# Delta-rule attention slots: values projected by channel with their taps on VectorE, SiLU on ScalarE, and a new order of the slot

## The chip, the cores and the metric

The kernel runs on 1 core of one Trainium2 chip. The metric is device time in microseconds (us) of one execution. Time before: median 5835.81 us of 3 runs (5833.74 to 5838.77).

## The reference, cut to what matters

Four stages run one after the other: a delta-rule attention, a mixture of experts, a windowed attention, and a last block. The change lies wholly in the first one:

```python
qkvz = x @ W_in                    # x is 8192 x 128 after a layernorm, W_in 128 x 4096
q, k, v, z = jnp.split(qkvz, 4, axis=-1)
# a causal convolution of 4 taps along the sequence, each of the 3072 channels of q, k, v by itself
qkv = jax.nn.silu(conv(concat(q, k, v), conv_w))
q = l2norm(q) * HD ** (-0.5); k = l2norm(k); g = -A * softplus(a + dt_bias); beta = sigmoid(b)
def step(S, inp):                  # 16 heads of 64, one step per token, S is 64 x 64 per head
    S = S * exp(gt)
    S = S + kt (x) ((vt - kt @ S) * bt)
    return S, qt @ S
y = norm_w * rmsnorm(y) * silu(z); out = y @ W_o
```

## The kernel before, in words

Everything of this change is in `delta_attention`. The 8192 tokens are 64 tiles of 128 tokens; a tile holds 64 tokens of each of two sequences. A loop of 8 turns is written out for 8 **slots**, one per tile, and a slot works on three tiles at once: it builds the triangular inverse for tile t in six levels, it solves with the inverse of the tile before, and it projects keys and queries for tile t + 1. A sequence has 256 tokens, so 4 slots: in the first slot of four nothing is carried (`goes_on(t)` is false, a **starting slot**, 2 of 8), in the others a state S is carried (a **carrying slot**, 6 of 8).

The order of work is written out by hand on every engine. There is no scheduler: each engine runs its own list in order, and semaphores join the lists. PSUM banks are handed over in three rings whose order of names is fixed: `proj` (2 banks, projections), `to_act` (4 banks, emptied by ScalarE) and `to_dve` (**2 banks**, emptied by VectorE). To fill a bank of a ring TensorE waits until the bank that many places back is emptied; a step that fills both banks of `to_dve` at once (`products`, `state`, `from_state`) waits until everything before it in that ring is emptied.

The steps of a slot, with the lines of the profile:

- `taps` (L942): a projection and its convolution at once, four float32 matmuls 128x512 with weights already multiplied by the tap (`wc`). k0, k1, v0, v1 are such chunks of 512 channels; v1's taps are spread between the level steps, partly as halves of 256 columns. `gate_tap` (L969) is one such matmul for z0, z1.
- `query_chunks` (L952): the queries are projected with channels on the partitions, 128x134, and their taps are applied by GpSimd (`convolve`, L1414 and L1419), two chunks per call.
- levels: `join_a` (L1049) multiplies, VectorE masks the result (L1650, at the last level L1655), `join_t` and `join_tt` (L1061, L1068) multiply again, ScalarE copies (L1332).
- solving steps r1 to r4 and o (L1097, L1087), each followed by `correct` on VectorE (L1604 to L1610).
- `state` (L1128) and `from_state` (L1142): S is updated; "ks" and "qs" are keys and queries times S. They are emptied at L1689 and L1699, and v loses ks at L1692.
- `products` (L1010): keys by keys and queries, emptied by `product` (L1577) with the decays `ex`.
- SiLU: ScalarE makes a tanh of the bank (L1248), VectorE computes (1 + tanh) times the bank (L1521). For the queries this is L1261 and L1532, and ScalarE copies the result into `kqT` (L1306, L1307).
- `project_out` (L991), `query_squares` (L962), `sum_squares_o` (L1549), `odd_columns` (L1597), `norm_o` on GpSimd (L1445 to L1447), `turn_heads` (L979, eight transposes).

## Time and profile before

| | |
|---|---|
| median of 3 runs | 5835.81 us |
| the profiled execution: its own time | 5841.28 us |
| its span, first to last instruction | 5838.3 us |
| TensorE busy in the span | 5122.9 us (88%) |
| VectorE, ScalarE, GpSimd busy | 3577.0, 2858.5, 2679.6 us |
| mean granted TensorE clock | 0.936 of full |
| from the first slot to the last | about 180 to 3386 us |

Durations of single instructions overlap at their ends, so the time that a group takes on its engine is read from its own start to the start of the next group. A row of the timeline has the start, the duration, the engine, the line, what is written and read, how many instructions were merged, and in brackets the idle time before it and what ended that. A float32 matmul of the program is two instructions in the trace where its moving operand is 128 rows deep, so "x8" of L942 is four taps.

### The profile page before, as it was taken

The numbers are of one execution on the slowest core, as the hardware profiler recorded it, in microseconds if no ns is written. First come the engines' busy times: TensorE is split into PE (matmuls) and PEld (weight loads), VectorE is DVE, ScalarE is ACT, GpSimd is POOL, SyncE is SP. The second block draws the span as 40 slices with busy tenths as digits, with TensorE's granted clock in tenths as the row PEclk, the third lists the DMA queues.
The fourth block names the chain that finished last, engine by engine and source line by source line (L and its number), as shares of the span: only waits on it lengthen the run. The fifth ranks groups of instructions, "written<-read, shape, count | busy, mean of one in ns | idle before, by whom it ended". The sixth has DMA issues, their size and how long they took to land. (4 is left out here: it accounts for less than half of the span.)

```text
span 5838.3 us, 206335 instructions
## 1 busy us (share of the span) xinstructions
PE 5122.9 (88%) x78381; PEld 3860.2 (66%) x78382; DVE 3577.0 (61%) x7018; ACT 2858.5 (49%) x5746; POOL 2679.6 (46%) x3029
## 2 busy tenths in 40 slices
PE   4899999999999999999999966779997899996696
PEld 3666666666776666666666755656665666665596
DVE  6666666666666666666666665454445666666544
ACT  1555555555555555555555511523333445443275
POOL 5666666666666666666666632410001100004653
PEclk9999999999999999999999977989999899996598
DMA  4000000000000000000000012210000000001124
GB/s 115 21 25 22 25 25 26 25 25 26 25 25 26 25 24 24 25 26 25 24 24 25 25 38 50 67 27 0 0 0 2 1 0 0 0 0 50 50 69 132
DMA packets 126316, 167.38 MB, mean 29 GB/s; under 512 B 33016, under 2 KB 110880, under 8 KB 123052
## 3 DMA queue, kind: packets, MB, share of 16 engines
q1 hardware_dynamic: 94924, 123.07, 7.1%
q0 software_dynamic: 14080, 26.64, 1.4%
q10 hardware_dynamic: 16640, 8.39, 0.7%
q8 instruction: 460, 7.54, 0.5%
q14 instruction: 212, 1.74, 0.1%
HBM read 118.84 MB, written 105.69 MB: 38 GB/s over the span
## 5 line engine op out<-in xcount | busy, mean ns | idle before, releaser
L942 PE MATMUL bank<-wc,shifted 128*128 128x512 f32 (+1 forms) x2344 | 1073.4, 579 | 11.5 <-issue 8.2
L942 PEld LDWEIGHTS bank<-wc,shifted 128*128 128x128 f32 x2344 | 411.2, 197 | 298.8 <-issue 285.9
L1332 ACT ACTIVATE TT<-bank 128x512 bf16<-128x512 f32 x640 | 367.7, 594 | 361.3 <-PE bank L1068 248.1
L1419 POOL TENSOR_TENSOR qa<-qa,qt 128x512 f32<-128x512 f32 x390 | 487.6, 1271 | 34.8 <-POOL qt L1414 34.8
L1097 PE MATMUL bank<-X,kqe 64*64 64x64 f32 x12480 | 447.2, 221 | 41.5 <-DVE rb L1604 19.5
L1414 POOL TENSOR_TENSOR qt<-qp,cq 128x256 f32<-128x256 f32 x780 | 459.4, 620 | 23.2 <-POOL qa L1419 23.2
L1097 PEld LDWEIGHTS bank<-X,kqe 64*64 64x64 f32 x12480 | 399.6, 134 | 87.9 <-issue 78.1
L1650 DVE TENSOR_TENSOR yb<-bank,masks 128x512 bf16<-128x512 f32 x512 | 352.0, 687 | 163.7 <-PE bank L1049 163.7
L1332 ACT ACTIVATE T<-bank 128x512 bf16<-128x512 f32 x512 | 287.2, 595 | 252.2 <-PE bank L1061 250.3
L3315 DVE TENSOR_REDUCE mxp_full<-bank_full 128x2 f32<-128x512 f32 x524 | 325.7, 685 | 112.6 <-PE bank_full L3064 112.6
L1806 POOL IOTA ids_l1m<- 128x128 int32 x1 | 0.2, 245 | 764.1 <-ACTq L146 764.1
L1049 PEld LDWEIGHTS bank<-T,mTb 128*128 128x128 bf16 x5120 | 202.6, 97 | 211.5 <-ACT T L1332 81.0
L1441 POOL TENSOR_TENSOR z<-z,o_rows 128x1024 f32<-128x1024 f32 x66 | 155.8, 2361 | 390.8 <-DVE z L1521 390.8
L1455 POOL TENSOR_SCALAR_AFFINE_SELECT kqe<-kqe 128x512 f32<-128x512 f32 x260 | 171.5, 660 | 328.0 <-DVE kqe L1577 298.8
L3233 ACT ACTIVATE pr_full<-bank_full 128x512 f32<-128x512 f32 x516 | 266.4, 603 | 97.5 <-PE bank_full L3093 97.5
L2826 POOL MEMSET ob<- 128x128 f32 x1 | 0.2, 204 | 656.3 <-POOLq L2939 656.3
L1049 PE MATMUL bank<-T,mTb 128*128 128x64 bf16 x5120 | 258.9, 194 | 48.0 <-ACT T L1332 48.0
L1604 DVE TENSOR_TENSOR rb<-v,bank 128x512 bf16<-128x512 f32 x260 | 178.3, 686 | 116.7 <-PE bank L1097 116.7
L1248 ACT ACTIVATE th<-bank 128x512 f32<-128x512 f32 x391 | 232.6, 595 | 25.1 <-PE bank L942 12.6
L3312 DVE TENSOR_REDUCE mxp_win<-bank_win 128x4 f32<-128x508 f32 x264 | 163.0, 682 | 110.3 <-PE bank_win L3055 110.3
L1414 POOL TENSOR_TENSOR qa<-qp,cq 128x256 f32<-128x256 f32 x260 | 153.6, 622 | 162.3 <-DVE TT L1592 158.7
L1592 DVE TENSOR_TENSOR TT<-mTb,mask 64x1024 bf16<-64x1024 bf16 x130 | 101.4, 780 | 204.3 <-ACT mTb L1297 202.3
(545 smaller groups left out, 12813.5 us busy)
## 6 DMA issues: line engine op xcount, KB each, us to landing
sent_l0f<-blank_l0f SPq DMA_DIRECT2D x64, 528.0 KB
sent_l1m<-blank_l1m SPq DMA_DIRECT2D x64, 528.0 KB
xin<-sent_l1m SPq DMA_DIRECT2D x139, 66.0 KB
taken_l1m<-back_l1m SPq DMA_DIRECT2D x16, 512.0 KB, 8.6
xin<-sent_l0f SPq DMA_DIRECT2D x75, 66.0 KB, 1.9
x_sb<-in_L_attn_x_dram SPq DMA_DIRECT2D x32, 128.0 KB, 2.8
cw_stage<-in_L_attn_conv_w_dram SPq DMA_DIRECT2D x4, 1024.0 KB, 6.2
x_rows<-x_sb ACTq DMA_DIRECT2D x8, 512.0 KB, 11.9
```

Of the source, the lines that this page charges most:

```text
L942: mm = pe.matmul(bk[:, cols], src[:, j, :], w["wc"][:, j, at * 512 + cols.start:at * 512 + cols.stop], start=(j == 0), stop=(j == TAPS - 1 ...
L1049: mm = pe.matmul(bk[:, i * HALF:(i + 1) * HALF], mTb[:, hh, :], left(T[:, hh, :], l), start=True, stop=True)
L1097: mm = pe.matmul(bk[of(s), i * D0:(i + 1) * D0], a[of(s), hh, :], X[of(s), hh, :], start=True, stop=True)
L1248: nc.scalar.activation(th[:, n % 2, :], proj.banks[n % 2][:, :], ACT.Tanh, scale=1.0 if ch[0] == "v" else 0.5).then_inc(th_ready.sem, 1)
L1332: nc.scalar.activation(dst, bk[:, :].rearrange("p (h a u) -> p h a u", h=8, u=1 << l), ACT.Copy).then_inc(actb.done.sem, 1)
L1414: ins = pool.tensor_tensor((qt if n else qa)[:, H, of(s)], qp[:, H, at:at + BS], tap, ALU.mult)
L1419: ins = pool.tensor_tensor(qa[:, H, :], qa[:, H, :], qt[:, H, :], ALU.add)
L1455: pool.affine_select(out=v, in_=v, compare_op=ALU.not_equal, fill=1.0, base=-s * BS, pattern=[[0, HALF_H], [-1, BS]], channel_multiplier=1 ...
L1604: ins = dve.tensor_tensor(rb[:, hs, :], v2[:, hs, :], bk, ALU.subtract)
L1650: dve.tensor_tensor(group(yb, G), bk[:, :].rearrange("p (a n) -> p a n", n=HALF), c["masks"][:, l, :].unsqueeze(1).to_broadcast([P, 8, HAL ...
L3233: nc.scalar.activation(pr[0:KEYS, u % 2, i, :], bk[0:KEYS, :], ACT.Exp, scale=SCALE).then_inc(st.done.sem, 1)
L3315: dve.tensor_reduce(mxp[:, 2 * first:2 * first + 2, at], bk[:, :].rearrange("p (s k) -> p s k", s=2), AX, ALU.max).then_inc(sc.done.sem, 1)
```

## The change

- The **values** leave `taps`. They are projected like the queries, with channels on the partitions (`value_chunks`, eight matmuls 128x134, two chunks at level 1 and two at level 2). ScalarE copies them out and makes the last tap by a scaled copy (`value_rows`: per bank one copy and two scaled copies 128x128). VectorE adds the other three taps in place (`value_taps`: 24 instructions 128x128 per slot, two SBUF inputs and a pointer scalar): 12 behind `sum_squares_o`, 4 ahead of the third product, 8 behind the fourth. In the next slot TensorE turns the result back (`turn_v`, eight transposes at level 1).
- **SiLU** is one activation of ScalarE (`silu`, `silu_q`) in place of tanh and a VectorE instruction; `kqT` exists twice, the queries are convolved straight into it, and the two copies into it go.
- **Order**: z0 and z1 are projected at the start of the slot, each in one piece; r2 comes behind level 1's transposes and value chunks; r3 and r4 move to levels 2 and 3, o behind level 3; the state update to level 4, with the decays and the first key chunk k0 behind it; the keys are turned at level 5. qs comes behind the first `products` and the first two query chunks, k1 is halved around the second `products`, `query_squares` goes near the end. VectorE scales the keys at level 2, and GpSimd makes their reciprocal roots in the middle of its convolution. The next rows are turned at level 3. `mTb` and `kqT` have two buffers.
- `delta_weights` makes the tap weights of the keys alone, in two parts rather than four; wv and the value taps cv are loaded beside wq and cq.

The diff, cut to its core:

```diff
+    QP = [f"qp.{i}" for i in range(PAIRS // 2)]
+    VP = [f"vp.{i}" for i in range(PAIRS // 2)]
+    VP_AT = {1: VP[0:2], 2: VP[2:4]}
+    TAIL = ["y.0", "y.1"]
+    EX = ["ex.0", "ex.1"]
+    KT = ["k.0", "k.1"]
...
+            if l == 3:
...
+            def turn_v(b, f, half):
+                if half == 0:
+                    pe.wait_ge(va_taps.sem, va_taps.at(b, V_TAPS * (f + 1)))
+                bk = proj.fill(pe, b, f"v{half}")
+                for i in range(4):
+                    mm = pe.transpose(bk[:, i * P:(i + 1) * P], va[:, half * 4 + i, :], c["ident"][:, :])
+                mm.then_inc(proj.full.sem, 1)
+            def query_chunks(b, i):
...
                 query_chunks(b, 0)
                 query_chunks(b, 1)
+                if goes_on(t):
+                    from_state(b, t, 1, "qs")
+                taps(b, src, "k1", 0, 2)
+                products(b, t, 1)
                 turn_y(b, t)
-                products(b, 1)
+                taps(b, src, "k1", 2, 2)
                 query_chunks(b, 2)
                 query_chunks(b, 3)
-                taps(b, shifted[1 - t % 2], "v0", 0, 2)
+                query_squares(b, t + 1)
                 project_out(b, t)
             def level_zero(b, t, G):
...
-                    taps(b, shifted[t % 2], "v0", 2, 2)
+                    gate_tap(b, "z0")
                     level_zero(b, t, 0)
                     level_zero(b, t, 1)
                     solve(b, t, "x", 0)
                     solve(b, t, "x", 1)
-                    taps(b, shifted[t % 2], "v1", 0, 2)
+                    gate_tap(b, "z1")
                     for l in range(1, LEVELS):
-                        step = f"r{l}" if l < 5 else "o"
                         for G in range(2):
-                            if l == 2 and G == 1:
-                                taps(b, shifted[t % 2], "v1", 3, 1, 0)
                             join_a(b, t, l, G)
                             if l > 1:
                                 join_tt(b, t, l - 1, G)
-                            if l == 1 and G == 1:
-                                taps(b, shifted[t % 2], "v1", 2, 1, 0)
-                            if step:
-                                solve(b, t, step, G)
-                            if l == 4:
-                                gate_tap(b, f"z{G}", 0 if G == 1 else None)
+                            if l in STEPS_AT:
+                                solve(b, t, STEPS_AT[l], G)
+                        if l == 4 and goes_on(t):
+                            state(b, t)
                         if l == LEVELS - 1:
-                            actb.was_done(pe, b, t, "h")
-                            taps(b, shifted[t % 2], "k0", 0, 4)
-                            if goes_on(t):
-                                state(b, t)
+                            turn_k(b, t)
                         for G in range(2):
                             if l < LEVELS - 1:
                                 join_t(b, t, l, G)
                             else:
                                 join_last(b, t, G)
-                        if l <= 2:
-                            taps(b, shifted[t % 2], "v1", l + 1, 1, 1)
+                        if l == 1:
+                            turn_v(b, t, 0)
+                            turn_v(b, t, 1)
+                        if l in VP_AT:
+                            value_chunks(b, 2 * l - 2)
+                            value_chunks(b, 2 * l - 1)
+                        if l == 3:
+                            turn_h(b, t + 2, "h")
+                        for step in {1: ["r2"], 3: ["o"]}.get(l, []):
+                            solve(b, t, step, 0)
+                            solve(b, t, step, 1)
                         if l == 4:
-                            turn_h(b, t + 2, "h")
-                            gate_tap(b, "z1", 1)
-                    query_squares(b, t + 1)
-                    decay(b, t, 0)
-                    decay(b, t, 1)
+                            decay(b, t, 0)
+                            decay(b, t, 1)
+                            actb.was_done(pe, b, t, "h")
+                            taps(b, shifted[t % 2], "k0", 0, 4)
                     if goes_on(t):
                         from_state(b, t, 0, "ks")
-                        taps(b, shifted[t % 2], "k1", 0, 2)
-                        from_state(b, t, 1, "qs")
                     decayed(b, t)
             b, t = turns - 1, U
-            taps(b, shifted[0], "v0", 2, 2)
...
+            def silu(b, ch, dst):
+                bk = proj.empty(act, b, ch)
+                half = int(ch[1]) * 8
+                nc.scalar.activation(dst[:, half:half + 8, :].rearrange("p h d -> p (h d)"), bk[:, :], ACT.Silu
+                                     ).then_inc(proj.done.sem, 1)
             def query_rows(b, i):
                 bk = actb.empty(act, b, f"qp.{i}")
...
+                bk = actb.empty(act, b, f"vp.{i}")
+                own = bk[:, :].rearrange("p (a n) -> p a n", a=2)[:, :, 0:NB * (LEAD + BS)]
+                nc.scalar.activation(vp[:, 2 * i:2 * i + 2, :], own, ACT.Copy)
+                for two in range(2):
+                    ch = 2 * i + two
+                    ins = nc.scalar.activation(by_seq(va[:, ch, :]),
+                                               own[:, two, :].rearrange("p (s n) -> p s n", s=NB)[:, :, LEAD:],
+                                               ACT.Copy, scale=w["cv"][:, ch, LEAD:TAPS])
+                ins.then_inc(actb.done.sem, 1)
...
                     right_side(b, t)
                     squares_k(b, t)
-                    tanh_of(b, "v0")
+                    silu(b, "z0", z2)
+                    silu(b, "z1", z2)
                     for l in range(1, LEVELS):
                         if l < LEVELS - 1:
...
+                        if l == 1:
+                            proj.was_full(act, b, t, "v1")
+                        if l in VP_AT:
+                            value_rows(b, 2 * l - 2)
+                            value_rows(b, 2 * l - 1)
+                        if l == 3:
+                            h_to_sbuf(b, t + 2, "h")
+                            dveb.was_done(act, b, t, "r3.1")
+                            silu(b, "v0", v2)
+                            silu(b, "v1", v2)
                         if l == 4:
-                            tanh_of(b, "z0")
-                            h_to_sbuf(b, t + 2, "h")
+                            decays(b, t)
+                        if l == 5:
+                            squares_o(b, t)
+                            silu_q(b, t + 1)
+                            keys_turned(b, t)
                         for G in range(2):
...
                     lone_wait(pool, tt_ready.sem, tt_ready.at(b, NB * (t + 1)), pool_passed)
-                    convolve(b, t + 1)
-                    rsqrt_k(b, t + 1)
...
+            def value_taps(b, f, half, j):
+                for ch in range(4 * half, 4 * half + 4):
+                    n = V_TAPS * f + 4 * (TAPS - 1) * half + 4 * j + ch % 4
+                    if j:
+                        dve.wait_ge(va_taps.sem, va_taps.at(b, n - 3))
+                    own = by_seq(va[:, ch, :])
+                    tap = vp[:, ch, :].rearrange("p (s n) -> p s n", s=NB)[:, :, j:j + BS]
+                    dve.scalar_tensor_tensor(own, tap, w["cv"][:, ch, j:j + 1], own, ALU.mult, ALU.add
+                                             ).then_inc(va_taps.sem, 1)
...
-                product(2)
-                product(3)
+                if t >= 0:
+                    value_taps(b, t + 1, 1, 0)
+                product(b, t, 2)
+                product(b, t, 3)
+                if t >= 0:
+                    value_taps(b, t + 1, 1, 1)
+                    value_taps(b, t + 1, 1, 2)
...
+                            correct(b, t, "r2", 0)
+                            correct(b, t, "r2", 1)
+                        if l == 2:
+                            scale_k(b, t)
                         if l == 3:
...
-                            bk = dveb.empty(dve, b, f"qs.{half}")
-                            dve.tensor_tensor(o[:, hs, :], bk[:, :].rearrange("p (a n) -> p a n", n=D0),
-                                              gate("eg", E)[:, hs, :], ALU.mult).then_inc(dveb.done.sem, 1)
+                    sum_squares_o(b, t)
+                    actb.was_done(dve, b, t, VP[3])
+                    for j in range(TAPS - 1):
+                        value_taps(b, t + 1, 0, j)
+                    actb.was_full(dve, b, t, f"tt.{LEVELS - 2}.1")
+                    odd_columns()
                     decayed(b, t)
```

## Rows read from the trace of the kernel before

**Rows 1.** One line, L1561, instructions by line: the once-a-slot addition, its first and last start.

```profile
L1561 DVE TENSOR_TENSOR x_sb<-x_sb,bank x66: 268/270/287, 180.9 to 3386.2; 128x128 f32 x64, 128x128 f32<-128x128 f32 x2
```

**Rows 2.** Busy time by stretch, nearly all slots: us, then busy (instructions) per engine, clock.

```profile
170.00:3390.00 3220.00, 3033.92 (x51393) 2224.00 (x51391) 2127.87 (x3194) 1828.97 (x3284) 2054.23 (x2305) 0.98 0.08 25
```

**Rows 3.** Timeline of TensorE, a carrying slot from its first level step to the next.

```profile
2014.66 0.64 PE L1037 MATMUL bank<-identb,mTb 128*128 128x64 bf16 x16
...
2022.93 0.68 PE L942 MATMUL bank<-wc,shifted 128*128 128x256 f32 x2
2023.45 0.40 PE L1049 MATMUL bank<-T,mTb 128*128 128x64 bf16 x8
...
2030.30 0.41 PE L1049 MATMUL bank<-T,mTb 128*128 128x64 bf16 x8 [0.46 <-ACT T L1332]
...
2048.22 2.97 PE L942 MATMUL bank<-wc,shifted 128*128 128x512 f32 x4
2051.12 1.16 PE L1142 MATMUL bank<-S,kqT 64*64 64x64 f32 x64
2052.21 1.09 PE L979 MATMUL bank<-ident,k 128*128 128x128 f32 x8
...
2055.27 1.10 PE L1010 MATMUL bank<-kqT 64*64 64x128 f32 x32 [0.24 <-ACT kqT L1307]
2056.30 1.18 PE L952 MATMUL bank<-hT,wq 128*128 128x134 f32 x8
2057.32 1.04 PE L979 MATMUL bank<-ident,z 128*128 128x128 f32 x8
...
2060.34 1.88 PE L942 MATMUL bank<-wc,shifted 128*128 128x512 f32 x4
2062.05 1.95 PE L991 MATMUL bank<-wo,X 128*128 128x128 f32 x16
...
2065.56 0.64 PE L1037 MATMUL bank<-identb,mTb 128*128 128x64 bf16 x16
```

**Rows 4.** Timeline of TensorE, the two ends of a starting slot.

```profile
2167.39 0.64 PE L1037 MATMUL bank<-identb,mTb 128*128 128x64 bf16 x16
...
2213.93 0.46 PE L1037 MATMUL bank<-identb,mTb 128*128 128x64 bf16 x10
```

**Rows 5.** Timeline of VectorE around the carried state, same carrying slot.

```profile
2040.52 0.74 DVE L1597 COPY T<-identb 128x1024 bf16<-128x1024 bf16 x1
...
2047.41 1.22 DVE L1549 TENSOR_REDUCE ss<-sqT 128x16 f32<-128x1024 f32 x1
2048.54 1.28 DVE L1689 TENSOR_TENSOR X<-bank,gate_eg_all 128x512 f32<-128x512 f32 x2
2049.86 1.23 DVE L1692 TENSOR_TENSOR v<-v,X 128x1024 f32<-128x1024 f32 x1
```

**Rows 6.** Small VectorE instructions, groups by line: busy us, mean ns.

```profile
L3345 DVE TENSOR_TENSOR x_sb<-x_sb,bank_full 128x128 f32 x64 | 18.5, 288 | 8.7
L2757 DVE TENSOR_SCALAR y<-bank5t,xin 128x128 f32<-128x128 f32 x136 | 47.7, 351 | 65.0 <-PE bank5t L2703 64.6 <-issue 0.4
```

**Rows 7.** Timeline of GpSimd, same carrying slot.

```profile
2022.49 2.36 POOL L1414 TENSOR_TENSOR qt<-qp,cq 128x256 f32<-128x256 f32 x4 [0.18 <-POOL qa L1419]
...
2033.16 2.93 POOL L1428 TENSOR_TENSOR rs<-rs,halves 128x16 f32<-128x16 f32 x1 [0.18 <-POOL rs L1427]
```

**Rows 8.** Timeline of ScalarE, a table load ahead of the slots, and the squares.

```profile
101.54 1.28 ACT L498 ACT_TABLE_LOAD   x1
...
2046.19 1.06 ACT L1282 ACTIVATE sqT<-o_rows 128x1024 f32<-128x1024 f32 x1 [1.33 <-PE bank L962]
```

**Rows 9.** Busy time by stretch, around the qs step (columns as in rows 2).

```profile
2048.20:2051.10 2.90, 2.90 (x8) 1.11 (x4) 2.85 (x4) 0.50 (x2) 2.63 (x3) 0.65 0.02 4
```

**Rows 10.** One line, L1446 of GpSimd: durations ns min/median/max over all slots.

```profile
L1446 POOL TENSOR_TENSOR fs<-fs,rs x66: 216/220/1085, 167.8 to 3375.0; 128x16 f32<-128x16 f32 x66
```

**Rows 11.** Timeline of GpSimd, the same line in the carrying slot of rows 3.

```profile
2050.12 1.04 POOL L1446 TENSOR_TENSOR fs<-fs,rs 128x16 f32<-128x16 f32 x1 [0.18 <-POOL fs L1445]
```

More of the change, by code:

```diff
@@ L681, in __init__, with first @@
         self.all = ahead + [n for s in slots for n in s] + behind
+    def first(self, name):
+        return self.all[:self.ahead].index(name) + 1
     def at(self, t, name):
@@ L1133, in from_state @@
             def from_state(b, t, a, name):
[L1135 to L1137 removed]
+                banks = dveb.fill(pe, b, f"{name}.0", dveb.uses.at(t, "s.1"), banks=2)
                 pe.sem_inc(pe_passed, 1)
@@ L1150, in _ @@
                 query_chunks(0, i)
+            for i in range(PAIRS // 2):
+                value_chunks(0, i)
             for ch in KK:
@@ L1337, in _ @@
                 query_rows(0, i)
+            for i in range(PAIRS // 2):
+                value_rows(0, i)
             for ch in KK:
-                tanh_of(0, ch)
+                silu(0, ch, k2)
             squares_k(0, -1)
             h_to_sbuf(0, 1, "h1", kept=False)
-            tanh_q(0, 0)
-            squares_q(0, 0)
             act.wait_ge(zeroed, 2)
             squares_o(0, -1)
+            decays(0, -1)
+            silu_q(0, 0)
+            act.wait_ge(none_before, 1)
+            keys_turned(0, -1)
             decayed(0, -1)
-            act.wait_ge(none_before, 1)
             with act.Fori(0, turns) as b:
@@ L1561, in add_out, with product @@
                 dve.tensor_tensor(x, x, bk[:, 0:P].unsqueeze(1), ALU.add).then_inc(dveb.done.sem, 1)
+            def product(b, t, i):
+                hb, two = divmod(i, 2)
+                own = slice(hb * HALF_H + two, (hb + 1) * HALF_H, 2)
+                if two == 0:
+                    actb.was_done(dve, b, t, f"ex.{hb}")
+                bk = dveb.empty(dve, b, f"kq.{i}")
+                e2 = ex[:, own, :].unsqueeze(2).to_broadcast([P, 4, 2, BS])
+                dve.tensor_tensor(kqe[1 - t % 2][:, own, :, :], bk[:, :].rearrange("p (h a n) -> p h a n", h=4, a=2),
+                                  e2, ALU.mult).then_inc(dveb.done.sem, 1)
@@ new lines, in past_output @@
+            def past_output(b, t):
+                E = bass.ds(b * U + t, 1)
+                dve.wait_ge(oz_ready.sem, oz_ready.at(b, tail(t)))
+                dve.wait_ge(sq_o.sem, sq_o.at(b, tail(t)))
+                for half in range(2):
+                    hs = slice(half, None, 2)
+                    bk = dveb.empty(dve, b, f"qs.{half}")
+                    dve.tensor_tensor(o[:, hs, :], bk[:, :].rearrange("p (a n) -> p a n", n=D0),
+                                      gate("eg", E)[:, hs, :], ALU.mult).then_inc(dveb.done.sem, 1)
@@ L1627, in _ @@
             dve.wait_ge(zeroed, 2)
-            for ch in KK:
-                silu(0, ch, k2)
+            dve.wait_ge(actb.done.sem, actb.done.at(0, 1 + len(QP) + len(VP)))
+            for half in range(2):
+                for j in range(TAPS - 1):
+                    value_taps(0, 0, half, j)
             sum_squares_k(0, 0)
-            silu_q(0, 0)
-            squares_by_token(0, 0)
             scale_k(0, -1)
@@ new lines, in _ @@
+                        if l == 4:
+                            if goes_on(t):
+                                dve.wait_ge(S_ready.sem, S_ready.at(b, carried(t - 1)))
+                                for s in range(NB):
+                                    bk = dveb.empty(dve, b, f"s.{s}")
+                                    dve.tensor_tensor(S[:, s, :, :], S[:, s, :, :],
+                                                      bk[:, :].rearrange("p (k n) -> p k n", n=D0),
+                                                      ALU.add).then_inc(dveb.done.sem, 1)
```

344 lines of the change are left out of this document (137 added, 207 removed).

## The prediction

> **What bounds the kernel now.** I read the busy times by stretch first. From 170 to 3390 us TensorE is busy for 3034 of 3220 us, VectorE 2128, ScalarE 1829, GpSimd 2054 [rows 2]: the attention is bound by TensorE's list, with waits of 6% at most visible. The once-a-slot addition gives the length of a slot: (3386.2 - 180.9) / 65 = 49.31 us [rows 1]. The timeline of TensorE gives the two kinds of slot: the carrying slot shown takes 2065.56 - 2014.66 = 50.90 us [rows 3], the starting slot 2213.93 - 2167.39 = 46.54 [rows 4]. With 6 and 2 of 8, the mean carrying slot is (8 x 49.31 - 2 x 46.54) / 6 = 50.2 us. In the slot of rows 3 TensorE's own work is 45.4 us; 3.7 us are short waits for masks and copies, most of them 0.2 to 0.5 us as the one at 2030.30 [rows 3], and 1.8 us are lost to the clock: the four instructions at 2048.22 take 2.90 us to the next start where the same four at 2060.34 take 1.71 [rows 3], and the granted clock of that stretch is 0.65 [rows 9], so part of it ran at 1.2 instead of 2.4 GHz, though TensorE had been busy ahead of it. Over all slots the clock is 0.98 [rows 2], about 1 us per slot.
>
> **What TensorE saves.** Removed per slot: v0 and the first half of v1, three groups of four instructions at 1.71 us (2062.05 - 2060.34), and four half-groups at 0.52 us (2023.45 - 2022.93) [rows 3]. With the starts between other kinds of matmul this is 7.5 us. Added: eight projections 128x134, of which query_chunks does four in 2057.32 - 2056.30 = 1.02 us, so 2.0 us; and eight transposes, 0.96 us as for z (an estimate from the row's 1.04 us less the overlap) [rows 3]. Net 7.5 - 3.0 = 4.5 us less per slot. If TensorE's work were all, that would be 64 x 4.5 = 288 us.
>
> **What VectorE gets.** Eight tanh products of 128x512 go, about 0.6 us apart: 4.8 us less. 24 taps come. No row shows one (two SBUF inputs and a pointer). The nearest: an addition 128x128 of 288 ns, and a 128x128 instruction with a pointer scalar of 351 ns [rows 6]. Neighbours overlap by about 0.09 us (the step from 2047.41 to 2048.54 is 1.13 against 1.22 [rows 5]), so a tap costs between 0.20 and 0.35 us; I take 0.26, because it has the pointer. 24 x 0.26 = 6.2 us: VectorE's total hardly moves and it is not the bound by its sum. Its order is what counts.
>
> **Where the taps lie.** In a carrying slot VectorE's list behind the ks banks is now: empty the two ks banks, subtract from v, sum_squares_o, 12 taps, odd_columns, and only then the products 0 and 1. TensorE's list is: ks, products (two banks), two query calls, qs. qs fills both banks of a two-bank ring, so it waits until the products 0 and 1 are emptied. From ks full to qs: 0.15 us to the first instruction, 1.32 for the pair (2049.86 - 2048.54), 1.13 for the subtraction, 1.13 for the sum [rows 5], 12 x 0.26 = 3.1 for the taps, 0.63 for the columns [rows 5], 1.3 for two products (as the pair at 2048.54), 0.1 back: 8.9 us. TensorE has products 1.03 and queries 1.02 to do meanwhile [rows 3]. It waits 8.9 - 2.05 = **6.8 us**, in one place or split between products and qs. In the kernel before, that stretch has k1, the turned keys and the rest of k1 in it, and waits 0.8 us. So this one order costs more than the matmuls save. The bounds: 6.1 us with taps of 0.20, 7.9 with 0.35.
>
> **Other waits.** Added: r2 fills the two-bank ring right ahead of a.2.0, about +0.7; level 1 has less filler ahead of t.1.1, +0.7; o.1 and then both masks are waited for ahead of state, +1.1; the scaled keys (1.13 us on VectorE) lie ahead of the level 3 masks, and their roots come later than that: GpSimd ends its second convolution step 2022.49 - 2014.66 = 7.8 us into the slot, then needs some 3.6 us (2.93 for the root [rows 7]), and it starts its slot about 1.5 us later than now because keep_q and the 1.9 us scaling of S come behind query_squares: +1.0. Gone: the waits that value_chunks and k0 now fill, -1.0 (the one at 2030.30 and its like), and -1.3 as r and o have the other work around them. Net +1.2; between 0 and +2.5, since each is a difference of two chains of equal length.
>
> **ScalarE.** The copies of the queries go (1.2 us), the value rows cost 4 x 0.9 = 3.6 us; in sum it stays far from the bound. The SiLU and the exponentials alternate, and the table load ahead of the slots takes 1.28 us [rows 8]; I count two in each slot. The first lies ahead of the decays, under k0 (3.5 us). The second lies between squares_o and silu_q: last level copy, squares 1.06 [rows 8], load 1.28, silu 0.65, turned keys 0.6, then products. In a carrying slot this ends before VectorE's list does, so it costs nothing; without that cover it would be 1.3 us. In a starting slot, with no ks, it is what ends last: TensorE waits about 3.6 us ahead of products, VectorE then keeps up. The Trainium skill, "ScalarE: Activation LUTs", section "What ACT_TABLE_LOAD costs", puts a switch at 2.66 us with the drain, and its section on table sets says to batch by set; this speaks against the order of this change. The row shows 1.28 us, with the next activation right behind it. By the page's figure starting slots would be 1.4 us longer, 16 x 1.4 = 22 us in all.
>
> **Starting slot.** 46.54 - 4.5 + 3.6 + 1.2, less 2.3 of two waits for the scaled z that it has now and that vanish behind the earlier order: 44.5; a second count, step by step, gave 45.7. I take 45.5, 1.0 less than before.
>
> **Moved at no cost.** The loads of decays on SP go out at qp.0, half a slot ahead of their use. Key weights: two parts fewer, two small loads more, ahead of the slots; GpSimd idles there for over 40 us, so nothing. The first tile gets 24 taps and a convolution behind the keys' roots: +5 us once; the last gets no v: -2.
>
> **Sum.** Carrying: 50.2 - 4.5 - 0.8 + 6.8 + 1.2 = 52.9 to 53.0 us, +2.8; 48 x 2.8 = +134. Starting: 16 x -1.0 = -16. Ends: +3. Together +121 on the profiled execution's own 5841.3: 5962; it stands 5.5 over the median of the runs, so **5957 us**, 2.1% slower. With the bounds of the taps (-34, +53), of the other waits (-58, +62) and of the clock, the case's own range is 5870 to 6050.
>
> **Rivals.**
> 1. *TensorE's sum decides (faster).* The 3.7 us of short waits and 1 us of clock loss sink into the one long wait, and none of my added ones shows. Carrying: 45.4 - 4.5 + 6.8 = 47.7, 2.5 less than 50.2; 48 x -2.5 - 16 x 2 = -152, so 5685 us; halfway is 5760. It decides from the point where the other waits and the clock together are under 2.5 us in a carrying slot. Against it: the level chains mask, multiply, copy are unchanged, and the long wait lies behind them, so it can't absorb them.
> 2. *The port (slower still).* L1446 takes 216 to 220 ns as a rule, and 1.04 us when it starts under the subtraction L1692 with its two SBUF inputs, till that ends at 2051.09 [rows 5, 10, 11]. If it holds the other way too, taps wait for GpSimd, which does its 2.93 us root right behind sum_squares_o, where the first 12 taps are: +2.9 us in carrying slots, 48 x 2.9 = 139: 6096 us. Against it: a root of 128x16 has little to read. The Trainium skill, "SBUF — State Buffer", section "Who interferes with whom", calls this an exclusive lock; by that rule the trace agrees for the one direction that rows 11 show.
> 3. *The clock (slower still).* Two long waits within some 8 us bring a stretch at 1.2 GHz into every carrying slot, as at 2048.22, where it costs 1.2 us: 48 x 1.2 = 58, twice that with two: 6015 to 6070.
> 4. *No difference.* Saving and wait cancel: other waits of -1.4 rather than +1.2.
>
> **Numbers.** A difference of 0.2% (12 us) is about what a measurement of this kernel tells from none. Chances: my forecast 0.60 (slower), rivals 2 and 3 together 0.17 (slower), rival 1 0.17 (faster), no difference 0.06. Slower 0.77, same 0.06, faster 0.17. The range reaches from near no change, which leaves out rival 1, to most of rivals 2 and 3: 5835 to 6085.
>
> **What would show it.** In the profile after: L942 at half its count; 24 instructions of value_taps per slot at 0.29 to 0.36 us; TensorE idle ahead of qs, released by VectorE's product, about 4 to 7 us in each carrying slot, and busy under 84% of the stretch; two table loads per slot; a starting slot of 45 to 46 us and a carrying one of 52 to 54. A carrying slot under 50 us, or no long wait ahead of qs or products, proves the main step wrong; taps far over 0.4 us mean the port; a clock under 0.95 in this stretch means rival 3.

## The result

The changed kernel takes 6016.92 us, median of 3 runs (6007.27 to 6020.54), against 5835.81 before: ratio 1.0306, 95% interval 1.0283 to 1.033, so 3.1% slower. The prediction was 5957 us, range 5835 to 6085. The profiled execution has a span of 6005.5 us.

First come the once-a-slot addition and the busy time over nearly all slots, which answer to [rows 1, 2]:

```profile
L1589 DVE TENSOR_TENSOR x_sb<-x_sb,bank x66: 286/288/290, 184.9 to 3564.4; 128x128 f32 x64, 128x128 f32<-128x128 f32 x2
170.00:3560.00 3390.00, 2824.19 (x51500) 2253.06 (x51492) 2262.83 (x4197) 2128.97 (x4053) 2136.18 (x2285) 0.93 0.07 24
```

By the prediction's count the mean slot is (3564.4 - 184.9) / 65 = 51.99 us, 2.7 more than before. That count takes in the short end behind the last slot, 29.8 us before and 26.6 after; the 64 slots alone have a mean of 49.62 us before and 52.39 after, 2.8 more. TensorE is busy for 83% of the stretch instead of 94%, and its mean granted clock has fallen from 0.98 to 0.93 (1.00 is 2.4 GHz, 0.50 is 1.2 GHz, below called the half clock). No other engine is near the length of the stretch.

TensorE's timeline over the later part of a carrying slot, which answers to [rows 3] (start, us to the end, line, operation; in brackets the idle time before it and what ended that):

```profile
2019.24 0.64 PE L1056 MATMUL bank<-identb,mTb 128*128 128x64 bf16 x16
...
2025.44 1.07 PE L966 MATMUL bank<-ident,va 128*128 128x128 f32 x8
2026.34 1.08 PE L954 MATMUL bank<-hT,wv 128*128 128x134 f32 x8
...
2048.87 1.16 PE L1158 MATMUL bank<-S,kqT 64*64 64x64 f32 x64
2052.35 1.10 PE L1026 MATMUL bank<-kqT 64*64 64x128 f32 x32 [2.32 <-ACT kqT L1240]
2053.38 1.18 PE L954 MATMUL bank<-hT,wq 128*128 128x134 f32 x8
2059.06 1.99 PE L1158 MATMUL bank<-S,kqT 64*64 64x64 f32 x64 [4.50 <-DVE kqe L1598]
2060.98 3.78 PE L944 MATMUL bank<-wc,shifted 128*128 128x512 f32 x4
2064.69 1.10 PE L1026 MATMUL bank<-kqT 64*64 64x128 f32 x32
...
2066.65 1.88 PE L944 MATMUL bank<-wc,shifted 128*128 128x512 f32 x4
2068.37 1.08 PE L954 MATMUL bank<-hT,wq 128*128 128x134 f32 x8
...
2073.71 0.64 PE L1056 MATMUL bank<-identb,mTb 128*128 128x64 bf16 x16
```

The slot takes 54.47 us. Two waits stand behind ks (L1158 at 2048.87): 2.32 us ahead of the products, 4.50 ahead of qs, 6.82 together. (In 25 of the 48 carrying slots the second wait is shorter, 2.9 to 4.0 us: there the half clock described next comes earlier, and the queries ahead of qs run longer.) Behind the second, qs takes 1.92 us to the next start where it took 1.09 before (2051.12 to 2052.21 in [rows 3]), and four tap matmuls take 3.71 where the same four take 1.72 at 2066.65. That is 2.8 us. The granted clock says why; this is the stretch by busy time (clock is the figure ahead of the last two):

```profile
2059.00:2064.70 5.70, 5.64 (x70) 3.01 (x71) 3.47 (x7) 1.26 (x2) 1.33 (x2) 0.50 0.01 3
2064.70:2070.00 5.30, 5.30 (x61) 4.17 (x60) 4.16 (x10) 1.95 (x5) 1.51 (x2) 1.00 0.00 0
```

TensorE ran at 1.2 GHz, then at 2.4 again. Over all slots the two waits come to this (waits of TensorE: us in all, times, longest):

```profile
PE bank L1158 <- DVE kqe L1598: 190.7, 48, 4.5
PE bank L1026 <- ACT kqT L1240: 164.3, 64, 3.3
```

VectorE's timeline, with one GpSimd instruction below it, shows what qs waits for, in the order that the prediction listed:

```profile
2050.19 1.29 DVE L1724 TENSOR_TENSOR X<-bank,gate_eg_all 128x512 f32<-128x512 f32 x2 [2.00 <-PE bank L1158]
2051.60 1.23 DVE L1728 TENSOR_TENSOR v<-v,X 128x1024 f32<-128x1024 f32 x1
2052.74 1.21 DVE L1577 TENSOR_REDUCE ss<-sqT 128x16 f32<-128x1024 f32 x1
2053.87 3.23 DVE L1556 SCALAR_TENSOR_TENSOR va<-vp,cv,va 128x128 f32<-128x128 f32 x12
2057.02 0.72 DVE L1637 COPY T<-identb 128x1024 bf16<-128x1024 bf16 x1
2057.64 1.27 DVE L1598 TENSOR_TENSOR kqe<-bank,ex 128x512 f32<-128x512 f32 x2
...
2055.26 3.06 POOL L1479 TENSOR_TENSOR fs<-fs,halves 128x16 f32<-128x16 f32 x1 [0.18 <-POOL fs L1478]
```

A tap costs 3.15 / 12 = 0.26 us here, with GpSimd's root beside it from 2055.26 on (3.06 us). Read from one start of level 0 to the next, carrying slots take 53.4 to 54.5 us, and 56.0 to 56.6 where the loop turns over; their mean is 54.4, against 50.7 before. Starting slots take 46.2 to 46.7 us, and one takes 44.6; their mean is 46.3, against 46.5 before. A starting slot:

```profile
1056.30 1.10 PE L1026 MATMUL bank<-kqT 64*64 64x128 f32 x32 [3.32 <-ACT kqT L1240]
1057.34 1.79 PE L954 MATMUL bank<-hT,wq 128*128 128x134 f32 x8
1058.91 3.00 PE L944 MATMUL bank<-wc,shifted 128*128 128x512 f32 x4
1061.85 1.10 PE L1026 MATMUL bank<-kqT 64*64 64x128 f32 x32
```

Here the wait ahead of the products is 3.32 us, and what follows ran in part at the half clock. The one starting slot of 44.6 us has the same wait and keeps the full clock (the first row below is its granted clock over the whole slot):

```profile
2283.96:2328.57 44.61, 38.65 (x656) 30.95 (x655) 31.81 (x60) 33.05 (x63) 32.94 (x35) 1.00 0.08 28
...
2315.68 1.10 PE L1026 MATMUL bank<-kqT 64*64 64x128 f32 x32 [3.32 <-ACT kqT L1240]
2316.72 1.18 PE L954 MATMUL bank<-hT,wq 128*128 128x134 f32 x8
2317.73 1.88 PE L944 MATMUL bank<-wc,shifted 128*128 128x512 f32 x4
2319.54 1.10 PE L1026 MATMUL bank<-kqT 64*64 64x128 f32 x32
```

The queries and k1 take 1.57 + 2.94 us to the next starts at the half clock and 1.01 + 1.81 without it. So the half clock costs this slot 1.7 us, and a wait of 3.32 us brings it in 15 of 16 starting slots, not in all. Before, no starting slot had it.

### The profile page after: what moved, and what is told of

It is laid out like the page before. It is cut to its first block and busy times, and to the rows that moved or that the text cites. A ratio compares the mean times of both kernels' runs of the same rounds, so it can differ in the third digit from the quotient of the medians.

```text
span 6005.5 us, 208872 instructions
## 1 busy us (share of the span) xinstructions
PE 4897.8 (82%) x78517; PEld 3878.7 (65%) x78518; DVE 3707.6 (62%) x8058; ACT 3165.9 (53%) x6527; POOL 2745.7 (46%) x3019
## 5 line engine op out<-in xcount | busy, mean ns | idle before, releaser
L944 PE MATMUL bank<-wc,shifted 128*128 128x512 f32 x1056 | 569.1, 678 | 2.6 <-ACT shifted L1252 2.6
L1449 POOL TENSOR_TENSOR kqT<-kqT,qt 128x512 f32<-128x512 f32 x390 | 501.8, 1309 | 34.8 <-POOL qt L1444 34.8
L1444 POOL TENSOR_TENSOR qt<-qp,cq 128x256 f32<-128x256 f32 x780 | 506.7, 681 | 11.8 <-POOL kqT L1449 11.8
L1556 DVE SCALAR_TENSOR_TENSOR va<-vp,cv,va 128x128 f32<-128x128 f32 x1560 | 488.2, 383 | 0.7 <-ACT va L1274 0.6
L944 PEld LDWEIGHTS bank<-wc,shifted 128*128 128x128 f32 x1056 | 217.0, 218 | 207.6 <-issue 190.2
L1026 PE MATMUL bank<-kqT 64*64 64x128 f32 x4160 | 157.7, 293 | 181.9 <-ACT kqT L1240 181.9
L1158 PE MATMUL bank<-S,kqT 64*64 64x64 f32 x6144 | 149.0, 265 | 190.7 <-DVE kqe L1598 190.7
L1240 ACT ACTIVATE X<-bank 128x512 f32<-128x512 f32 x262 | 142.3, 594 | 294.2 <-PE bank L992 202.1
L1026 PEld LDWEIGHTS bank<-kqT 64*64 64x64 f32 x4160 | 125.0, 142 | 260.3 <-issue 260.3
L1323 ACT ACTIVATE mTb<-kqe 64x512 bf16<-64x512 f32 x260 | 163.3, 628 | 232.9 <-POOL kqe L1487 228.2
```

The lines of the kernel that those rows point to most:

```text
L944: mm = pe.matmul(bk[:, :], src[:, j, :], w["wc"][:, j, at * 512:(at + 1) * 512], start=(j == 0), stop=(j == TAPS - 1))
L1026: mm = pe.matmul(bk[of(s), i * 2 * BS:(i + 1) * 2 * BS], kq[rows(two), pr, 0, of(s)], kq[rows(two), pr, :, of(s)], start=True, stop=True)
L1444: ins = pool.tensor_tensor((qt if n else qa)[:, H, of(s)], qp[:, H, at:at + BS], tap, ALU.mult)
L1449: ins = pool.tensor_tensor(qa[:, H, :], qa[:, H, :], qt[:, H, :], ALU.add)
L1556: dve.scalar_tensor_tensor(own, tap, w["cv"][:, ch, j:j + 1], own, ALU.mult, ALU.add).then_inc(va_taps.sem, 1)
```

## The experiments

The table has the medians of the kernels; the ratio is to the kernel before, run on the same chip. The last column counts the slots in which the granted clock falls at all, out of the 47 carrying and 16 starting slots between two starts of level 0.

| kernel | us | ratio (95%) | mean clock, 900 to 3000 us | slots with half clock, carrying and starting |
|---|---|---|---|---|
| before | 5835.8 | 1 | 0.98 | 29, 0 |
| changed | 6016.9 | 1.0306 (1.0283 to 1.033) | 0.93 | 47, 15 |
| taps behind the state | 5933.2 | 1.0152 (1.0134 to 1.017) | 0.97 | 34, 14 |
| k1 ahead of qs | 5943.3 | 1.0179 (1.0162 to 1.0195) | 0.96 | 47, 14 |
| one table set | 5989.5 | 1.0255 (1.024 to 1.027) | 0.95 | 47, 7 |
| reordered, first try | 5961.6 | 1.0203 (1.0184 to 1.0222) | 0.94 | 38, 15 |
| taps at ks | 5787.0 | 0.9915 (0.99 to 0.993) | 0.97 | 28, 16 |
| filler ahead of qs | 5969.0 | 1.0226 (1.0211 to 1.0242) | 0.98 | 27, 15 |
| reordered, second | 5688.4 | 0.9736 (0.9722 to 0.9749) | 1.00 | 6, 1 |
| k1 ahead of the products | 5680.6 | 0.9724 (0.9711 to 0.9737) | 0.99 | 24, 0 |
| k0's SiLU earlier | 5618.0 | 0.9618 (0.9605 to 0.9631) | 1.00 | 0, 0 |

**Taps behind the state.** The 12 taps leave the chain ahead of the products:

```diff
                                                       ALU.add).then_inc(dveb.done.sem, 1)
+                            actb.was_done(dve, b, t, VP[3])
+                            for j in range(TAPS - 1):
+                                value_taps(b, t + 1, 0, j)
...
                     sum_squares_o(b, t)
-                    actb.was_done(dve, b, t, VP[3])
-                    for j in range(TAPS - 1):
-                        value_taps(b, t + 1, 0, j)
```

> The changed kernel with one edit: VectorE does its first 12 taps between the state and the last masks, where the changed kernel leaves it idle for 3.4 us, instead of between the subtraction and the decayed products. My theory (VectorE's order sets the wait ahead of qs): the 3.15 us of these taps leave the chain ks, subtraction, sum, taps, columns, products, so the wait ahead of qs falls from 4.5 to about 1.4 us in a carrying slot. With it the half clock behind it should go (qs and k1 took 2.8 us more than at the full clock): 3.15 + 2.8 = 5.95 us less in 48 slots, 286 us, about 5731 us. If the clock falls there whatever VectorE does, only 3.15 x 48 = 151 us go: 5866. Starting slots stay at 46.3 us. Rival 2 (the port): taps do not keep their 0.26 us beside GpSimd's 2.4 us product and the last masks come late, which gives back 1 us or more: 5780 or above even with the full clock. If the wait is not VectorE's at all, no change: 6017.

Measured 5933: 84 us less, not 286. The wait ahead of qs fell to 2.08 us, but the taps made a new one. VectorE and, below, GpSimd in one slot of this kernel:

```profile
1999.44 7.20 DVE L1556 SCALAR_TENSOR_TENSOR va<-vp,cv,va 128x128 f32<-128x128 f32 x12
2006.57 1.27 DVE L1695 TENSOR_TENSOR last<-bank,masks 128x512 bf16<-128x512 f32 x2
...
1999.81 2.41 POOL L1473 TENSOR_TENSOR z<-z,o_rows 128x1024 f32<-128x1024 f32 x1
2002.19 1.95 POOL L1507 TENSOR_TENSOR kd<-k,gate_dec_all 128x1024 f32<-128x1024 f32 x1
```

The twelve taps, 3.15 us in the changed kernel, take 7.20 beside two large GpSimd products, 4.05 more, nearly the length of both (4.36); in a slot with the first product alone they take 5.55. The longest single tap is 2.45 us. So a tap that meets such a product waits until it ends, and the last masks and all behind them come late: TensorE waits 2.89 us ahead of the last level. Starting slots, expected at 46.3 us, rise to 47.0 in the mean. Rival 2's mechanism is real, at another place than it was put.

**k1 ahead of qs**, on TensorE alone:

```diff
                 query_chunks(b, 1)
+                taps(b, src, "k1", 0, 2)
                 if goes_on(t):
                     from_state(b, t, 1, "qs")
-                taps(b, src, "k1", 0, 2)
                 products(b, t, 1)
```

> The changed kernel with one edit on TensorE alone: the first two key taps k1 are issued ahead of qs instead of behind it. VectorE's order and its 12 taps stay, so qs can start no earlier than now. What is told apart is the wait from the clock. Theory: qs still waits for VectorE, but some 2.8 us instead of 4.5, and k1 is hidden in it. If the long wait is what brings the half clock, qs and all behind it run at the full clock: products 1 then come when VectorE has emptied qs, some 3.1 us sooner than now, 48 x 3.1 = 149 us, about 5868 us. If the clock still falls (two waits of 2.3 and 2.8 us are left), qs takes 1.9 us and the gain is 2.4 us: 48 x 2.4 = 115, about 5902. If the wait counted for nothing and only TensorE's sum decides, no change: 6017.

Measured 5943, slower than both figures expected, 5868 and 5902. The wait ahead of qs is 2.78 us as expected and 1.48 follows it, but the half clock does not go, it moves: it is in all 47 carrying slots, and in this one it comes behind qs.

```profile
1544.75 1.16 PE L1158 MATMUL bank<-S,kqT 64*64 64x64 f32 x64 [2.78 <-DVE kqe L1598]
1547.39 1.99 PE L1026 MATMUL bank<-kqT 64*64 64x128 f32 x32 [1.48 <-DVE o_rows L1608]
1549.31 1.97 PE L992 MATMUL bank<-ident,z 128*128 128x128 f32 x8
1551.07 3.14 PE L944 MATMUL bank<-wc,shifted 128*128 128x512 f32 x4
```

It thus does not take one wait of 4.5 us: 2.3, 2.8 and 1.5 us apart from each other bring it as well.

**One table set.** Every `ACT.Silu` becomes `ACT.Tanh`; no table load is left in the slots. The kernel leaves out the SiLU, so its output is not the reference's, and its time is compared alone.

> The changed kernel with every SiLU of this attention computed as a tanh, which lies in one table set with the exponentials, so that the two table loads per slot vanish; the SiLU is what this kernel leaves out, and its output is not the reference's. Theory: in a carrying slot VectorE's list ends last, so the products start 1.28 us sooner and qs starts as before: nothing. In a starting slot the wait ahead of the products falls from 3.3 to 2.0 us: 16 x 1.28 = 20 us, about 5997 us; if with it the clock stays whole behind the wait (the queries and k1 behind it now take 1.9 us more than at the full clock), 16 x 3.2 = 51 us: 5966. Rival: the loads are paid in every slot, 64 x 1.3 = 83 us: 5934. By the figure of the Trainium skill, ScalarE: Activation LUTs, section What ACT_TABLE_LOAD costs, a starting slot would win 2.7 us, 16 x 2.7 = 43 us: 5974. The other stages see other values, so the attention's own stretch is what is compared.

Measured 5989, 27 us less. In a carrying slot the products come earlier, but qs then waits 5.24 us instead of 4.50: nothing gained (mean 54.5 us against 54.4). A starting slot takes 44.6 us in the mean instead of 46.3, 16 x 1.7 = 27 us, which is the whole gain. Its wait ahead of the products falls from 3.32 to 1.90 us. Nine of 16 starting slots now keep the full clock and take 44.1 to 44.3 us, and there 0.79 us of the 1.42 comes back as a wait ahead of products 1; the changed kernel's one starting slot at the full clock takes 44.6. So the loads cost where the prediction put them, but the loads themselves are worth 0.3 to 0.5 us of a starting slot, and the rest is clock.

**Reordered, first try.** The taps as in the first run; squares of o, their sum and the odd columns ahead of ks; the exponentials behind the turned keys:

```diff
                         if l == 4:
-                            decays(b, t)
-                        if l == 5:
                             squares_o(b, t)
                             silu_q(b, t + 1)
+                        if l == 5:
                             keys_turned(b, t)
...
+                    decays(b, t)
                     decayed(b, t)
```

> The changed kernel with its order mended at four places, same work: the first 12 taps between the state and the last masks; the squares of o, their sum and the odd columns ahead of ks; the SiLU of the queries right behind the transposed level 4 copies; the exponentials (and their table load) behind the turned keys and the last level's copies instead of at level 4. Theory: the wait ahead of qs falls from 4.5 to about 0.5 us, that ahead of the products from 2.3 to about 1.5 (the two ks banks must be empty), the half clock goes (2.8 us): a carrying slot of about 47 us instead of 54. A starting slot loses its 3.3 us wait and 1.9 us of half clock: 41 us. Sum: 6017 - 48 x 7.5 - 16 x 5.2 = 5574 us, faster than the kernel before (5836) and near what rival 1 of the prediction gave for TensorE's sum alone. Rival: other engines take over as the bound (GpSimd's convolution ends only 24.5 us into the slot, the exponentials reach VectorE late), then half of this: about 5800. If neither the order nor the loads count, 6017.

Measured 5962 against 5574 expected and 5800 for the rival, a clear miss. VectorE's taps meet up to three GpSimd products; a starting slot reads:

```profile
1033.07 8.55 DVE L1556 SCALAR_TENSOR_TENSOR va<-vp,cv,va 128x128 f32<-128x128 f32 x12
1041.55 1.27 DVE L1695 TENSOR_TENSOR last<-bank,masks 128x512 bf16<-128x512 f32 x2
```

TensorE waits 3.25 us there, half clock follows, and ScalarE's load ahead of k0 now delays the next slot by 0.9 us.

**Taps at ks.** The same 12 taps where GpSimd multiplies nothing, 8 ahead of ks and 4 behind product 1:

```diff
                 product(b, t, 1)
+                if t >= 0:
+                    value_taps(b, t + 1, 0, TAPS - 2)
                 if goes_on(t):
...
+                    actb.was_done(dve, b, t, VP[3])
+                    for j in range(TAPS - 2):
+                        value_taps(b, t + 1, 0, j)
                     if goes_on(t):
```

> The changed kernel with VectorE's first 12 taps split and moved to where GpSimd multiplies nothing: 8 of them behind the last masks, ahead of ks (VectorE is idle there for 2.0 us and GpSimd's product for kd has just ended), 4 behind the decayed product 1, where VectorE waits for qs. In the run with the taps behind the state the same 12 took 5.55, 7.20 or 8.55 us beside one, two or three large GpSimd products, against 3.15 us in the changed kernel beside GpSimd's root. Theory (the port): here they keep 0.26 us each; ks is emptied some 0.1 us later, the rest of the chain is 3.15 us shorter, the wait ahead of qs 1.4 us. 3.15 us less in 48 slots is 151 us (5866); with the clock whole behind it, 2.8 us more: 5731. As the two waits left (2.3 and 1.4 us) are still there, I expect between these, about 5800 us. Rival (taps are slow wherever they lie beside other instructions of VectorE, or the wait is another engine's): no better than the kernel with the taps behind the state, 5933.

Measured 5787, about 5800 expected, and 0.8% faster than the kernel before, with the interval clear of 1. One move of VectorE's work is worth 230 us, 3.15 x 48 = 151 of it by count; most of the rest is clock, which now stays whole in 19 carrying slots:

```profile
1530.41 2.18 DVE L1556 SCALAR_TENSOR_TENSOR va<-vp,cv,va 128x128 f32<-128x128 f32 x8
1532.50 1.28 DVE L1729 TENSOR_TENSOR X<-bank,gate_eg_all 128x512 f32<-128x512 f32 x2
```

The wait ahead of qs is 1.37 us. Apart from the slots where the loop turns over, 37 of 40 carrying slots last 48.8 to 49.2 us. The starting slots all have the half clock behind their wait of 3.32 us, and are no shorter than in the changed kernel (mean 46.9 us).

**Filler.** Work that the kernel does not need, in the place of the wait:

```diff
+                if goes_on(t):
+                    bk = proj.fill(pe, b, "k1")
+                    for n in range(3):
+                        pe.matmul(bk[:, :], src[:, 0, :], w["wc"][:, 0, 512:1024], start=True, stop=True)
+                    # the two taps of k1, then qs
```

> The changed kernel with more work for TensorE: in the carrying slots the first two key taps k1 go ahead of qs, and ahead of them the first of these taps is done three times more (its result is written over), 2.6 us that the kernel does not need. So TensorE is busy where it waited 4.5 us, and qs starts no earlier. Compared with the kernel that only has k1 ahead of qs (5943 us), this has 48 x 2.6 = 123 us more of matmuls and the same work otherwise. Theory (idle time brings the half clock): qs and what follows run at the full clock, a carrying slot takes 54.5 - 2.8 - 1.7 + 1.5 = 51.5 us, about 5871 us: more work, less time. If idle time is not what brings it, the clock still falls and the time is no less than 5943; if TensorE's sum decided, it would be about 6017 + 123 = 6140.

Measured 5969: more work than in the kernel with k1 ahead of qs, and 26 us slower instead of 72 faster. The theory is half borne out. Twenty of 47 carrying slots keep the full clock, where none did with k1 ahead of qs, and those not at a turn of the loop take 51.6 to 51.9 us, as expected (51.5). In the others the half clock came with the wait ahead of the products, which was still there, and hit the filler (six matmuls in 3.52 us in the slot read instead of 2.57), so that such a slot takes 52.7 to 53.1 us. Less idle time keeps the clock more often, but a filler of 2.6 us costs as much as it gives back; whether filling all waits would keep it in every slot is not told by this run.

**Reordered, second.** The taps as at ks, the squares of o and the queries' SiLU at level 4, the exponentials behind the turned keys, k0's SiLU where ScalarE idles:

```diff
+                    value_taps(b, t + 1, 0, TAPS - 2)
+                    odd_columns()
...
                 squares_q(b, t + 1)
+                silu(b, "k0", k2)
                 to_bf16(0)
...
                             keys_turned(b, t)
+                            decays(b, t)
```

> The same work as the changed kernel, the order mended on the grounds of the runs so far. VectorE: the squares' sum of o behind the state; 8 taps behind the last masks, 4 taps and the odd columns behind the decayed product 1. ScalarE: squares of o and the SiLU of the queries at level 4, exponentials (with their table load) behind the turned keys, the SiLU of k0 (with its load) behind the squares of the queries, where ScalarE idles. Theory: ahead of the products only the emptying of ks is left (about 1.1 us), ahead of qs about 0.6 us, no half clock or little of it: a carrying slot of about 47.5 us, a starting one of about 42: 6017 - 48 x 6.4 - 16 x 4.4 = 5640 us. With the half clock in every slot still (2 us each) 5770. Rival: the two-bank ring between ks, products and qs bounds it at the time of the kernel before, 5836, or above.

Measured 5688, between the 5640 expected and the 5770 with the half clock in every slot. In a carrying slot (48.2 us, 47.5 expected) TensorE waits 1.60, 0.37 and 0.65 us ahead of the products, qs and products 1; a starting slot takes 43.6 (42 expected). The clock is 1.00 from 900 to 3000 us and 0.99 from 170 to 3300; the 0.97 in the next expectation is too low.

**k1 ahead of the products**, queries around qs:

```diff
+                taps(b, src, "k1", 0, 2)
                 products(b, t, 0)
+                taps(b, src, "k1", 2, 1)
                 query_chunks(b, 0)
                 if goes_on(t):
                     from_state(b, t, 1, "qs")
+                taps(b, src, "k1", 3, 1)
+                query_chunks(b, 1)
                 products(b, t, 1)
```

> The mended order (5688 us) with three of TensorE's and VectorE's entries moved once more: the first two key taps k1 between ks and the products, the third and two query calls around qs, the fourth and the other two behind qs, all four ahead of products 1; the odd columns behind VectorE's last 8 taps. In the mended order TensorE waits in a carrying slot 1.60 us ahead of the products (ks has to be emptied), 0.37 ahead of qs and 0.65 ahead of products 1. Theory (these three are the two-bank ring's turn-arounds, and what lies between them only has to be as long as they are): all three vanish, 2.6 us less in 48 slots, 126 us, and with fewer waits the clock is whole more often (it averages 0.97 now): about 5560 us. Rival 1: VectorE's list is full from ks to the next slot, so what TensorE saves comes back as a wait for the turned z or ahead of the next slot's masks: about 5690, no change. Rival 2: half.

Measured 5681, rival 1's answer. All three waits are gone. In their place there is one of 0.91 us ahead of the output projection in most carrying slots, with one of 0.54 ahead of the next level 0; the first brings the half clock in one slot and not in another:

```profile
1506.83 3.63 PE L1004 MATMUL bank<-wo,X 128*128 128x128 f32 x16 [0.92 <-ACT X L1241]
...
1974.98 2.05 PE L1004 MATMUL bank<-wo,X 128*128 128x128 f32 x16 [0.91 <-ACT X L1241]
```

**k0's SiLU earlier.** One move on ScalarE, ahead of the query rows:

```diff
+                silu(b, "k0", k2)
                 query_rows(b, 0)
                 query_rows(b, 1)
                 squares_q(b, t + 1)
-                silu(b, "k0", k2)
                 to_bf16(0)
```

> The last order (5681 us) with one edit on ScalarE: the SiLU of k0 and its table load go right behind the exponentials and the last level's copies, where ScalarE is idle for 2.7 us, instead of behind the squares of the queries. In the last run TensorE waited 0.92 us ahead of the output projection, for ScalarE's copies of the turned y, which lay behind that load; and the projection behind it took 3.5 us instead of 1.9 in one of the slots read, though TensorE had worked for 14 us with no wait. Theory: the copies come 1.9 us sooner, the wait of 0.92 and the one of 0.54 ahead of level 0 vanish: 48 x 1.4 = 67 us, about 5613. As to the clock: if the half clock there is brought by the wait, no slot shows it now and 1.6 us more go where it was; if it comes from the dense work ahead of it, it stays, now without any wait near it.

Measured 5618, 5613 expected. The projection takes 2.03 us in every slot, with no wait ahead of it, and no slot has the half clock: the granted clock is 1.00 from 175 to 3140 us. TensorE's list is the same here as in the run before, so this is the run that comes nearest to changing the waits alone; here the dense list alone does not bring the half clock. Carrying slots take 46.8 us, starting ones mostly 43.4; this order of the same work beats the kernel before by 3.8%.

## Why the prediction was right, and where it was not

- **TensorE's saving, 4.5 us.** Right as far as rows show it. The taps fell to less than half in number (L942 x2344 before, L944 x1056 now), projections and transposes of v take 0.92, 1.00 and 0.90 us to the next start, 2.8 of the 3.0 forecast.
- **A tap at 0.26 us, 24 per slot.** 0.26 beside the root; 24 in a slot, as forecast. Of the second 12, 4 take 1.13 us and 8 take 2.97, 0.37 each and above the 0.35 allowed for; they lie behind the fourth product, beside two GpSimd instructions of 0.82 and 0.69 us, and no wait of TensorE follows from them.
- **The wait behind ks, 6.8 us.** Right. Measured 2.32 + 4.50 = 6.82, split in two as the prediction left open. Moving the 12 taps alone (taps at ks) took 3.1 us off it and turned 3.1% slower into 0.8% faster: VectorE's order was the cause.
- **ScalarE.** Two loads of 1.28 us per slot, free in carrying slots, a wait ahead of the products in starting ones: 3.32 us against 3.6. With the loads gone this wait fell by 1.42 us, though the slot at the full clock by only 0.3 to 0.5. The Trainium skill, "ScalarE: Activation LUTs", section "What ACT_TABLE_LOAD costs", puts a switch at 2.66 us, a load of 1.28 and a drain of 1.38; the trace agrees with the load, and the 1.42 us leave no room for the drain.
- **Everything else, clock apart.** Forecast -4.5 for TensorE, -0.8 for a wait that goes and +1.2 for other waits, so -4.1 us in a carrying slot besides the 6.8. A carrying slot at the full clock took 49.74 us before, and the one read would take 54.47 - 2.8 = 51.7: 6.8 more and 4.9 less. A starting slot at the full clock went from 46.5 to 44.6 us, 1.9 less where 1.0 was forecast. Both came out 0.8 to 0.9 us better than the sum has them; which term did it was not told apart.
- **The clock: the term that was mis-sized.** The sum left the clock loss where it was, at 1 us per slot. Both sides of that are off. In the kernel before, a carrying slot with the half clock takes 50.9 us and one without 49.74, so the loss there is 1.2 us (the prediction reads 1.8 in this slot, its own rows give 2.90 - 1.71 = 1.2); with 29 of 47 carrying slots and no starting one it is 0.7 us in the mean carrying slot and none in a starting one. In the changed kernel it is 2.8 us in the carrying slot read, an estimated 2.4 in the mean one (half of TensorE's time at the lower clock from qs on), and 1.7 in 15 of 16 starting ones. That is 48 x 1.7 + 16 x 1.6 = 107 us more by this estimate, not the 60 that separate 5957 from 6017. About 50 us of the miss were hidden by the better terms above, and that is luck. This is rival 3, and the prediction's own sign for it, a clock under 0.95, was there (0.93). It gave 6015 us for one more stretch of 1.2 us per carrying slot, near the measured time with about half of the true loss in it. Its condition, two long waits close together, was met, and it should have been part of the forecast, since the forecast itself put 6.8 us of waiting in one place. What it missed is the starting slot, where one wait of 3.32 us did the same.
- **Rival 2, the port.** Wrong for this kernel: the root of 128x16 holds up no tap. Right two products further up, as the runs with the taps behind the state show. The Trainium skill, "SBUF — State Buffer", section "Who interferes with whom", calls the port an exclusive lock; the 2.45 us tap beside a 2.41 us product agrees, the tap of 0.26 us beside the root of 3.06 does not.
- **Rival 1, 5685 us.** TensorE's sum did not decide in the changed kernel. With the order mended, the same work took 5688 and then 5618 us: the saving was there, behind a two-bank ring and the lists of VectorE and ScalarE.
- **Left open.** What exactly brings the half clock. Waits matter: it is in all 47 carrying slots with 6.8 us of waiting in two places, in 28 with 3.7 us at most (taps at ks), in 24 with a last wait of 0.91 us, and in none once that wait is gone from the same TensorE list. But they do not decide alone: slots of one kernel with the same waits come out with it and without it, and the kernel before has it in 29 carrying slots, behind 0.24 us after a dense stretch in the slot of [rows 3, 9].

## What to carry to other kernels

Before work is taken off the bounding engine, write down the list of the engine that gets new work from the moment the shared banks fill to the moment they are empty: where the new instructions stand in it mattered more (230 us) than what they cost in sum. Put small VectorE instructions with two SBUF operands where GpSimd multiplies nothing large, not simply where VectorE idles. A forecast of several microseconds of waiting in one place on TensorE should carry a price for the half clock as well.

## What the hardware showed beyond that

- VectorE's tap (scalar_tensor_tensor, 128x128, both operands in SBUF) has a median of 339 ns and reaches 2450 ns beside GpSimd products of 128x1024; twelve take 3.15, 5.55, 7.20 and 8.55 us beside the root, one, two and three GpSimd products in the slots read, and 9.3 at most.
- GpSimd pays much less: the two products beside these taps took 2.41 and 1.95 us, against 2.37 and 1.92 in the changed kernel.
